# A reasoning tower on one core: turns and sums of the remaining fields in slots 10 to 14 of the MIX layer

### Which function is being tuned?

```python
e = jnp.stack([tbl_0[ids[:, 0]], ..., tbl_7[ids[:, 7]]], axis=1)          # 512 x 8 x 1024
t = jnp.tanh(relu(e[:, not_idx] @ Wn1 + bn1) @ Wn2 + bn2); iv = e.at[:, not_idx].set(t)
and_out, or_out = (relu(concat(iv[:, a], iv[:, b]) @ W1 + b1) @ W2 + b2 for each pair)
sum_res = and_out.sum(axis=1) + or_out.sum(axis=1) + jnp.einsum('bfh,f->bh', iv, remaining)
z = sum_res / count
h = relu(concat(z, dense) @ W_top1 + b_top1); h = relu(h @ W_top2 + b_top2); y = h @ W_top3
```

### What does the change do?

In the MIX loop on DVE the four `turn_rem` pieces stand in slots 10, 11, 12 and 13 (they stood in 7, 9, 11 and 13), and the four `add_rem` pieces in 11, 12, 13 and 14 (they stood in 8, 10, 12 and 14). Nothing is added or taken out, and no other engine's program changes.

```diff
-                if k in (7, 9, 11, 13):
-                    turn_rem((k - 7) // 2)
-                if k in (8, 10, 12, 14):
-                    add_rem((k - 8) // 2)
+                if k in (10, 11, 12, 13):
+                    turn_rem(k - 10)
+                if k in (11, 12, 13, 14):
+                    add_rem(k - 11)
```

### What does the profiler show before the change?

How to read it: one execution, slowest core, us unless ns; L and a number is a source line. 1 busy time by engine, 2 the same in 40 slices (tenths; PEclk the granted TensorE clock), 3 DMA queues, 4 the chain that set the end, 5 groups by cost and what they waited for, 6 DMA issues and landing times.

```text
span 540.0 us, 6047 instructions
## 1 busy us (share of the span) xinstructions
PE 528.4 (98%) x2354; PEld 436.7 (81%) x2354; DVE 388.3 (72%) x364; ACT 233.5 (43%) x252; POOL 241.5 (45%) x191
## 2 busy tenths in 40 slices
PE   7699999999999999999999999999999999899998
PEld 7588888888888888888888888888888888688885
DVE  5576888786778798755968887867873992974742
ACT  2344846654548444535354454223223523223422
POOL 5318807338435796672544857355452740000000
PEclk9699999999999999999999999999999999999999
DMA  7966958569486869766553546878875789332200
GB/s 234 366 109 127 216 157 221 140 107 179 143 279 183 182 153 174 141 131 120 152 160 119 176 139 192 280 261 299 311 259 197 259 289 235 117 118 78 80 0 0
DMA packets 37983, 95.62 MB, mean 177 GB/s; under 512 B 4470, under 2 KB 5110, under 8 KB 37954
## 3 DMA queue, kind: packets, MB, share of 16 engines
q0 software_dynamic: 20416, 54.74, 40.0%
q1 hardware_dynamic: 17250, 40.40, 22.7%
q10 hardware_dynamic: 288, 0.09, 0.1%
HBM read 93.12 MB, written 2.10 MB: 176 GB/s over the span
## 4 chain that ended last, share of the span: by engine, by line
PE 86%; DMA 6%; DVE 4%; issue 1%; ACT 1%; POOL 1%; SPq 0%; POOLq 0%; DVEq 0%; ACTq 0%
PE mm L481 28%; PE mm L482 28%; PE mm L483 28%; DMA fld<-rem_dram 3%; DMA fld<-table,field_rows_i 1%; DMA rem_dram<-fld 1%; DMA w_ring<-Wn 1%; DVE fld L974 1%; PE mm L492 1%; DVE w_lo L809 0%; DVE fld L987 0%; ACT w_hi L646 0%; PE mm L626 0%; POOL fld L471 0%; DVE x_lo L998 0%
## 5 line engine op out<-in xcount | busy, mean ns | idle before, releaser
L481 PE MATMUL mm<-x_hi,w_hi 128*128 128x512 f32 x744 | 291.1, 391 | 5.0 <-DVE x_lo L820 3.2
L482 PE MATMUL mm<-x_lo,w_hi 128*128 128x512 f32 x744 | 290.6, 391 | 0.0
L483 PE MATMUL mm<-x_hi,w_lo 128*128 128x512 f32 x744 | 290.5, 390 | 0.0
L481 PEld LDWEIGHTS mm<-x_hi,w_hi 128*128 128x128 f32 x744 | 140.3, 189 | 35.3 <-issue 6.0
L483 PEld LDWEIGHTS mm<-x_hi,w_lo 128*128 128x128 f32 x744 | 140.3, 189 | 29.3
L482 PEld LDWEIGHTS mm<-x_lo,w_hi 128*128 128x128 f32 x744 | 140.4, 189 | 29.0
L402 POOL DMA_INDIRECT nat<-table,quarter_rows x96 | 135.0, 1406 | 62.0 <-DVE fld L868 34.6
L646 ACT ACTIVATE w_hi<-w_ring 128x1024 fp32r<-128x1024 f32 x69 | 73.2, 1062 | 185.0 <-PE mm L483 181.7
L809 DVE TENSOR_TENSOR w_lo<-w_ring,w_hi 128x1024 fp32r<-128x1024 f32 x69 | 83.9, 1216 | 66.2 <-ACT w_hi L646 66.1
L402 POOL DMA_INDIRECT fld<-table,field_rows_i x32 | 45.8, 1433 | 48.9 <-DVE fld L974 34.8
L868 DVE STREAM_TRANSPOSE fld<-nat 128x1024 f32<-128x1024 f32 x24 | 51.7, 2153 | 1.9 <-DMA nat<-table,quarter_rows 1.9
(11 more groups left out here) (111 smaller groups left out, 288.4 us busy)
## 6 DMA issues: line engine op xcount, KB each, us to landing
w_ring<-Wa SPq DMA_DIRECT2D x24, 512.0 KB, 4.4
w_ring<-Wo SPq DMA_DIRECT2D x24, 512.0 KB, 4.6
w_ring<-Wn SPq DMA_DIRECT2D x16, 512.0 KB, 4.5
w_sum<-Wn POOLq DMA_DIRECT2D x12, 512.0 KB, 6.1
w_sum<-Wa POOLq DMA_DIRECT2D x12, 512.0 KB, 6.2
w_ring<-Wt SPq DMA_DIRECT2D x5, 512.0 KB, 3.2
w_sum<-Wn SPq DMA_DIRECT2D x4, 512.0 KB, 7.7
w_ring<-Wn POOLq DMA_DIRECT2D x4, 512.0 KB, 8.7
```

Of the source, the lines that this page charges most:

```text
L481: pe.matmul(bank, wh, xh, start=first, stop=False, skip_group_check=True)
L482: pe.matmul(bank, wh, xl, start=False, stop=False, skip_group_check=True)
L483: return pe.matmul(bank, wl, xh, start=False, stop=last, skip_group_check=True)
```

### How long did it take before?

| what | value |
|---|---|
| time, median of 3 runs | 543.07 us (540.4 to 543.38) |
| the profiled execution's own time | 541.81 us |
| its span in the trace | 540.0 us |
| PE busy | 528.4 us, 98% |
| DVE busy | 388.3 us, 72% |
| ACT busy | 233.5 us, 43% |
| granted TensorE clock, mean | 0.991 |

### What was predicted before the run?

The prediction took PE (98% busy) to bound the kernel. It summed 543.07 - 1.76 = 541.3 us, then put the time at 541.0 us because the wait may be longer in slower runs, range 539.2 to 542.4.

### Faster or slower?

The edit saved 0.62% of the run time.

| what | before | after |
|---|---|---|
| time, median | 542.39 us (540.05 to 544.43, 21 runs) | 539.11 us (538.06 to 540.54, 21 runs) |
| ratio to before, 95% interval | | 0.9938 (0.9927 to 0.995) |
| the profiled execution's own time | 541.81 us | 540.11 us |
| its span | 540.0 us | 538.3 us |
| PE busy | 528.4 us | 528.5 us |

The kernel before, timed again beside it, has a median of 542.39 over 21 runs, 0.68 us under that of the three runs that the forecast started from. The two profiled executions differ by only 1.7 us, and before spread over 4.4 us, after over 2.5.

What follows compares the result with a forecast made beforehand.

Steps and rivals of the forecast that it cites:

- PE bounds the kernel and stops in MIX at one place only: PE is 98% busy; in MIX its one idle time is 1.76 us ahead of slot 8.
- the first turn in slot 10 meets a finished read-back: On DVE in MIX, the turn follows at about 465.5, about 6 us after the landing of 459.34; no wait is left.
- the moved pieces fit: On DVE in MIX, five slots need 24.4 us of 27.2, so PE should not wait.
- earlier weight loads might crowd the read-back: Read-back lands some 19 us later, at about 478; DVE holds up slot 11 about 5 us, giving 546 us; slower 0.04.
- the wait's price: PE's idle time ahead of slot 8 of MIX, 1.76 us, is saved by moving the first turn.
- the wait may be longer in slower executions: The wait ahead of slot 8 hangs on a DRAM round trip; the time was put at 541.0 instead of 541.3 us.
- The sum's other term: The whole kernel's starting time before the change, 543.07 us, from which 1.76 us was subtracted.

### Why the forecast had the cause right and the size wrong

The main cause, shown: in its old slot, 7 of MIX, the first turn (the first of the four transposes of the summed remaining fields) made DVE wait for that sum to come back from DRAM, and DVE makes the low parts of the operands that PE needs for slot 8 only behind it. With the turn alone moved one slot later, behind those low parts, the kernel took 538.67 us, and with all pieces in their old slots but the wait taken away (the turns read the sum as it lay, without the rearrangement) 539.02 us, against 539.11 for the whole change and 542.39 to 542.74 for the kernel before. With the turn one slot earlier it took 546.31 us. So the place of one wait is the whole gain; the new slots of the other seven pieces bring nothing that can be told from zero, where the two single edits are known to 0.2 and 0.3% either way.

Point by point:

- That PE bounds the kernel and stops in MIX at one place only, ahead of slot 8: right for the trace that it was read from, and after the change PE's idle time there is zero. Other traces show a second, smaller stop ahead of slot 4, which the change does not touch: 0.23 us in the changed kernel, 0.30 and 0.86 us in two more traces of the kernel before.
- That the first turn in slot 10 meets a finished read-back: right. In the changed kernel it starts at 465.88 with no idle time before it; forecast was about 465.5.
- That the moved pieces fit, and no slot makes PE wait: right. PE shows no wait from slot 8 on. The forecast called slot 12 the fullest at 5.8 us of work on DVE, while its own figures make that slot 10, at 5.9; slot 10 took 5.8 us, from 463.60 to 469.42, and nothing hung on it.
- That earlier weight loads might crowd the read-back until it hurts: it did not happen. The longest transfer of the round trip took 15.7 us instead of 14.9. The last one was issued at 444.5, so the sum was back by about 460.2, over five microseconds ahead of the turn at 465.88.
- The step that failed is the size of one term, the wait's price of 1.76 us in "543.07 - 1.76 = 541.3", which was taken from one execution. The forecast did say that the wait may be longer in slower executions, but gave that only 0.3 us, and so 2.07 us of gain in all where 3.28 were measured; it held a gain of over 0.5%, which came, for less likely (0.27) than staying within 0.5% (0.69). Three more traces of the same kernel show 2.99, 2.38 and 2.43 us of idle time; that the one at hand had caught the shortest was bad luck. The longest transfer of the round trip took 14.9 us there and 15.9, 15.4 and 15.6 us in the other three. And idle time was not the whole price: in those three the granted clock was 0.50, which is the 1.2 of the two levels 1.2 and 2.4 GHz, for about 3.4 us behind the idle time, which made the rest of the kernel another 1.5 to 1.6 us longer than the first trace would give. Counted from the end of slot 7, the wait cost 2.03, 4.74, 4.27 and 4.32 us in the four traces. The gain of 3.28 us lies between them.
- The sum's other term was off as well: it started from 543.07 us, the median of three runs, and the 21 runs timed beside the change have 542.39. So 0.68 us of the 1.89 us between 541.0 and 539.11 come from the starting point and 1.21 from the gain.
- The scatter carried a hint. The three runs known at the time went from 540.4 to 543.38 us, more than the 1.76 us seen; the 21 later ones went from 540.05 to 544.43, and after the change from 538.06 to 540.54. A term that varies is worth its typical size, not the size in the trace at hand; the median of 543.07 against the profiled execution's 541.81 already said that this execution was a quick one.

On the clock, the Trainium skill, page "TensorE: Matmul & The Clock Gate", section "What's actually happening", says that the array's clock is gated between these two levels by how busy PE has lately been. The traces agree: 0.50 behind idle times of 2.38 to 4.40 us in mid-kernel, 1.00 behind the one of 1.76 us and in all of MIX in the three traces without a stop ahead of slot 7 or 8.

What stays open is how often the clock fell in the timed executions. Their recorded mean clocks allow only a rough estimate: 0.9936 over 21 runs of the kernel before, 0.9951 over the 11 runs of the two kernels in which PE had no read-back to wait for (the turn alone one slot later, and the wait taken away), on the same chip. The difference, 0.0015 x 540 = 0.8 us, would be the clock's share of the 3.2 us between their mean times (542.14 and 538.93), which leaves 2.4 us for the idle time, about what two of the four traces show. Against the 21 runs of the changed kernel, at 0.9943, the share would be 0.4 us. Both are smaller than in three of the four traces, and both suppose that the start of the kernel averages out, which is not shown: in the first 30 us the lowered clock took about 5.2 us of full-speed time in the first trace of the kernel before and in that of the changed kernel, and 3.3 to 3.4 us in the other three of before. So the first trace has a mean clock of 0.991, like the three in which the clock fell in mid-kernel, and the changed kernel's has 0.990 without such a fall.

### What carries over to other kernels?

An engine that runs in program order and feeds the bottleneck should meet a wait for a long transfer only behind the parts that the bottleneck needs next: here one slot later was enough, though DVE then still waited 4.91 us. When a wait hangs on a transfer, take its price from several executions, or from the spread of the timed runs, not from one trace. And look at the granted clock behind every idle time of TensorE: a stop of 2.4 us was worth 4.3.

### What did the runs show of the hardware?

- A stop of TensorE of 2.38 us in mid-kernel, after more than 400 us at full clock, was followed by about 3.4 us at half clock; so were stops of 2.43, 2.99 and 4.40 us. One of 1.76 us was not. At half clock the 128x512 matmuls come every 0.43 us instead of every 0.23.
- DVE kept its program order: in the first trace slot 8's high part was ready at 452.33, and its low part was made only at 461.41, behind the waiting turn, though DVE sat idle for 11.12 us ahead of that turn. This is what the Trainium skill, page "TensorE: Matmul & The Clock Gate", section "Architectural detail: the array is 16× 32×32, not 1× 128×128", states of the queues of ScalarE and VectorE, which it calls strict FIFO.
- The same program on the same data took 539.27 to 544.82 us in 21 executions. Part of that is the one read-back: in four traces its landing shifted by up to 1.3 us against the end of slot 7, and the time from there to the end of the kernel went from 77.85 to 80.56 us. In the three kernels in which PE did not wait for it the executions spread over 1.2 to 2.5 us. The time ahead varied too: slot 7 ended between 461.06 and 463.01.
